# Three adjacency blocks of a two-layer graph network multiplied unsplit in float32, and a bias add moved to a later stage

### What is the reference?

```python
# layer 0
A_hat = adj + eye(4096)
d = rsqrt(sum(A_hat, axis=1))                      # 0 where the sum is not positive
g = (d[:, None] * A_hat * d[None, :]) @ x @ W.T + b
x = layernorm(x + g)
# layer 1
scale = 1 / (sum(adj, axis=1) + beta)
agg = adj @ x + beta[:, None] * x
x = layernorm(x + scale[:, None] * agg @ kernel + bias)
```

### What was edited?

Blocks (4,2), (5,3) and (5,1) join the unsplit ones: ScalarE and VectorE no longer split them, and TensorE takes the float32 block and float32 features. These features have to be kept until their last use, so panels 4, 5 and 7 share one tile `kept_y` (before, panel 7 alone had it, and 4 and 5 used the scratch tile `fold_f`), with waits that hold a panel's write until the use of the one before is over. The addition of b0 to the features of panels 4 to 7, until now done on VectorE right after their scaling, is done in the last stage of layer 0, from its seventh block on, one panel ahead of each block.

```diff
-LATE_WHOLE = {(LAST, I) for I in (0, 4, 3, 2, 1, 7)}
+LATE_WHOLE = {(LAST, I) for I in (0, 4, 3, 2, 1, 7)} | {(4, 2), (5, 3), (5, 1)}
+
+KEPT = [J for J in range(WHOLE, NP) if any(b[0] == J for b in LATE_WHOLE)]
...
-        fold_f, last_scaled = sb("fold_f", [P, B]), sb("last_scaled", [P, T * F])
+        fold_f, kept_y = sb("fold_f", [P, B]), sb("kept_y", [P, T * F])
...
+        def kept_until(J):
+
+            return 1 + max(u.index for u in [u for st in stages for u in st] + flow if u.whole and u.J == J)
...
-                y = scaled[:, t, :] if t < WHOLE else fold_f[:, :] if t < LAST else last_scaled[:, :]
+                y = scaled[:, t, :] if t < WHOLE else kept_y[:, :] if t in KEPT else fold_f[:, :]
+                if t in KEPT[1:]:
+                    vec.wait_ge(whole_used, kept_until(KEPT[KEPT.index(t) - 1]))
+                    vec.wait_ge(y_ready, KEPT[KEPT.index(t) - 1] - WHOLE + 1)
...
+                if t < WHOLE:
+                    add_bias0(t)
+
+            def add_bias0(t):
+                if t >= WHOLE:
+                    vec.wait_ge(y_ready, t - WHOLE + 1)
                 link(nc.vector.tensor_tensor(feat[:, t, :], feat[:, t, :], b0_sb[:, :], ALU.add))
...
+                if n >= 6:
+                    add_bias0(n - 6 + WHOLE)
...
-                y = scaled[:, u.J, :] if u.J < WHOLE else last_scaled[:, :]
+                y = scaled[:, u.J, :] if u.J < WHOLE else kept_y[:, :]
```

### Where does the old version spend its time?

The page is one execution under the profiler, slowest core; times in us unless marked ns, Lnnn a source line. Parts: engine busy times, 40 slices in busy tenths (PEclk is TensorE's granted clock), DMA queues, the critical chain, the costliest instruction groups (busy, mean ns, idle before and its releaser), DMA issues.

```text
span 476.2 us, 5020 instructions
## 1 busy us (share of the span) xinstructions
PE 439.8 (92%) x1760; PEld 287.4 (60%) x1760; DVE 358.2 (75%) x548; ACT 245.5 (52%) x321; POOL 38.2 (8%) x46
## 2 busy tenths in 40 slices
PE   4688979999998996999999999899999999999994
PEld 0022414344465555566786667678778888888873
DVE  0020618379699799777568779899999998999793
ACT  1000000003447037633557778868979788888871
POOL 1010101010100200020000210100010010101011
PEclk9859989999998998999999999999999999999997
DMA  8999999899995999999758778989999999997001
GB/s 340 414 418 419 423 416 420 319 420 387 421 363 200 404 418 396 408 424 420 301 193 337 276 284 326 350 297 356 365 383 366 396 374 399 355 410 293 22 1 45
DMA packets 24648, 161.43 MB, mean 339 GB/s; under 512 B 2864, under 2 KB 3376, under 8 KB 5552
## 3 DMA queue, kind: packets, MB, share of 16 engines
q1 hardware_dynamic: 23472, 159.15, 84.1%
q10 hardware_dynamic: 1152, 1.97, 1.1%
HBM read 159.01 MB, written 2.10 MB: 338 GB/s over the span
## 4 chain that ended last, share of the span: by engine, by line
PE 59%; DVE 15%; DMA 13%; SPq 4%; issue 4%; ACT 3%; POOL 0%; DVEq 0%; ACTq 0%; POOLq 0%
PE bank L840 14%; PE bank L856 14%; PE bank L858 13%; PE bank L857 13%; DVE work L576 6%; DMA blocks<-adj_in 6%; DMA staging_blocks<-adj_in 5%; DVE low_blocks L583 5%; PE bank L910 2%; DMA blocks<-rows_in 2%; SPq L352 2%; PE bank L873 2%; ACT hi_a L423 2%; DVE low_early L583 1%; PE bank L898 1%
## 5 line engine op out<-in xcount | busy, mean ns | idle before, releaser
L583 DVE TENSOR_TENSOR low_blocks<-blocks,hi_a 128x1024 fp32r<-128x1024 f32 x166 | 197.2, 1215 | 21.5 <-ACT hi_a L423 21.0
L423 ACT ACTIVATE hi_a<-blocks 128x1024 fp32r<-128x1024 f32 x166 | 166.6, 1051 | 41.9 <-PE bank L858 35.1
L856 PE MATMUL bank<-hi_a,hi_x 128*128 128x512 f32 x256 | 103.1, 403 | 2.3 <-DVE low_blocks L583 2.3
L858 PE MATMUL bank<-hi_a,lo_x 128*128 128x512 f32 x256 | 99.8, 390 | 0.0
L857 PE MATMUL bank<-low_blocks,hi_x 128*128 128x512 f32 x256 | 99.7, 390 | 0.0
L840 PE MATMUL bank<-blocks,scaled 128*128 128x512 f32 x200 | 88.2, 594 | 0.0
L840 PEld LDWEIGHTS bank<-blocks,scaled 128*128 128x128 f32 x200 | 37.6, 190 | 43.5 <-issue 42.3
L856 PEld LDWEIGHTS bank<-hi_a,hi_x 128*128 128x128 f32 x256 | 48.1, 188 | 16.3 <-DVE low_blocks L583 5.9
L857 PEld LDWEIGHTS bank<-low_blocks,hi_x 128*128 128x128 f32 x256 | 48.1, 188 | 10.1 <-issue 1.0
L858 PEld LDWEIGHTS bank<-hi_a,lo_x 128*128 128x128 f32 x256 | 48.1, 188 | 10.2
L856 PE MATMUL bank<-hi_a,hi_y 128*128 128x512 f32 x104 | 45.9, 441 | 7.2 <-DVE low_early L583 4.0
(11 more groups left out here) (98 smaller groups left out, 373.1 us busy)
## 6 DMA issues: line engine op xcount, KB each, us to landing
blocks<-adj_in SPq DMA_DIRECT2D x120, 1024.0 KB, 6.0
early_blocks<-adj_in SPq DMA_DIRECT2D x12, 1024.0 KB, 14.7
staging_blocks<-adj_in SPq DMA_DIRECT2D x5, 1024.0 KB, 11.0
blocks<-rows_in SPq DMA_DIRECT2D x5, 1024.0 KB, 8.6
late_y_blocks<-adj_in SPq DMA_DIRECT2D x4, 1024.0 KB, 6.1
feat<-x_in SPq DMA_DIRECT2D x8, 256.0 KB, 13.0
out<-work ACTq DMA_DIRECT2D x7, 256.0 KB, 3.6
late_y_blocks<-rows_in SPq DMA_DIRECT2D x1, 1024.0 KB, 16.6
```

Source lines behind the costliest of these rows:

```text
L423: nc.scalar.activation(hi_a[:, half % NHI, :], slot_of(u.load.slot)[:, h * HALF:(h + 1) * HALF], ACT.Copy).then_inc(hi_ready, 1)
L583: nc.vector.tensor_tensor(low_of(u.load.slot)[:, here], slot_of(u.load.slot)[:, here], hi_a[:, half % NHI, :].bitcast(f32), ALU.subtract). ...
L856: nc.tensor.matmul(dst[:, :], hf, ha, start=start and kk == 0, stop=False)
L858: last = nc.tensor.matmul(dst[:, :], lf, ha, start=False, stop=done)
```

### How fast was the old version?

| | us |
|---|---|
| time, median of 3 runs | 477.23 (476.98 to 479.11) |
| the profiled execution, its own time | 477.97 |
| its span in the profile | 476.2 |
| TensorE (PE) busy | 439.8 (92%) |
| VectorE (DVE) busy | 358.2 (75%) |
| ScalarE (ACT) busy | 245.5 (52%) |
| TensorE busy in 180 to 190 us of the span | 6.34 of 10 |
| TensorE busy in 190 to 200 us of the span | 10.00 of 10 |

### Did it help?

The kernel now needs 0.85% more time.

The changed kernel takes 482.03 us (median of 6 runs, 480.56 to 483.70); the kernel before took 478.33 us in the same runs (476.98 to 479.26). The ratio is 1.0085, interval 1.0056 to 1.0113: slower by 0.85%, about 4 us, where 472.6 us had been forecast.

What follows compares the result with a forecast made beforehand. The bound was when TensorE reaches stage 6's unsplit blocks (195.29 us). Of 7.7 us taken from VectorE, 4.7 us was to arrive, TensorE's extra 2.4 us already inside, giving 472.6 us, between 469.8 and 475.6.

Steps and rivals of the forecast that it cites:

- TensorE waits 9.5 us for low parts, and taking low parts from VectorE shortens that: Stages 5 and 6: TensorE waits 9.5 us in all; three low parts of 2.35 us, 7.0 us, leave VectorE.
- An unsplit block costs TensorE about 0.8 us more, 2.4 us for three: Stages 5 and 6, TensorE: unsplit block 3.5 us, split one 2.7 us; about 2.4 us more for three, falling where TensorE idles.
- The moved bias adds count as nothing: One 0.68 us add leaves stage 6's chain; in the last stage, where VectorE waits for ScalarE, the adds cost nothing.
- VectorE's later work moves up by the low parts taken out: VectorE, stages 5 and 6: one low part of 2.35 us leaves stage 5, so it ends about 2.3 us earlier; two leave stage 6.
- Transfers move up by 2.3 us, and the chunk sum at 184.85 us with them: Stage 6: transfers move up as stage 5 ends earlier, about 2.3 us; ScalarE's chunk sum comes at 182.5 us.
- The way to a slower kernel that the forecast named: Stages 5 and 6: transfers don't move, chunk waits set the pace, TensorE's 2.4 us are added, 479.6 us; slower had chance 0.05.
- Once TensorE is at the unsplit blocks behind stage 6's split ones (195.29 us before), nothing else holds it: From stage 6's last unsplit blocks TensorE works almost without a gap to the end; they start near 190.5 us, 4.7 us gained.

### Why was the prediction wrong?

**The main cause.** The changed kernel took 482.03 us instead of 478.33 because one entry of VectorE's list changed places; with that one swap undone it took 478.15 us. The change moved the low part of block (4,5) ahead of the row-sum add of block (7,5) in VectorE's list, and the load of (1,6), with every transfer behind it, waits for that add. The timeline of VectorE at the end of stage 5, before and then changed:

```profile
146.70 2.28 DVE L576 TENSOR_TENSOR work<-work,blocks 128x2048 f32<-128x2048 f32 x1
148.91 2.35 DVE L583 TENSOR_TENSOR low_blocks<-blocks,hi_a 128x1024 fp32r<-128x1024 f32 x2
151.18 2.28 DVE L576 TENSOR_TENSOR work<-work,blocks 128x2048 f32<-128x2048 f32 x1
153.38 2.35 DVE L583 TENSOR_TENSOR low_blocks<-blocks,hi_a 128x1024 fp32r<-128x1024 f32 x2
```

```profile
146.97 2.28 DVE L582 TENSOR_TENSOR work<-work,blocks 128x2048 f32<-128x2048 f32 x1
150.11 2.36 DVE L589 TENSOR_TENSOR low_blocks<-blocks,hi_a 128x1024 fp32r<-128x1024 f32 x2 [0.85 <-ACT hi_a L429]
152.38 2.29 DVE L582 TENSOR_TENSOR work<-work,blocks 128x2048 f32<-128x2048 f32 x1
```

In the first, the low part at 148.91 us is that of (4,0), the add at 151.18 us is that of (7,5), and the low part of (4,5) follows it. In the second, the low part at 150.11 us is already that of (4,5): it waits 0.85 us for ScalarE, whose high part stands behind a chunk sum, and the add of (7,5) comes after it. With a low part less to make, the add starts 1.2 us later. SyncE's queue in both, 140 to 165 us, before and then changed (waiter, whom it waited for, total, times, longest):

```profile
SPq L352 <- DVE work L576: 9.0, 1, 9.0
```

```profile
SPq L358 <- DVE work L582: 10.8, 1, 10.8
```

That is the wait of the load of (1,6) for the add. Behind it the transfers stop. The windows view (stretch us, its length, busy time of PE, PEld, DVE, ACT, POOL with counts in brackets, granted TensorE clock as a share of full speed, DMA share, GB/s), before and then changed:

```profile
150.00:155.00 5.00, 4.96 (x18) 3.27 (x18) 5.00 (x5) 4.78 (x6) 0.00 (x0) 0.96 0.19 29
155.00:160.00 5.00, 4.16 (x17) 2.13 (x16) 3.74 (x7) 0.00 (x0) 0.62 (x1) 1.00 0.94 395
```

```profile
150.00:155.00 5.00, 2.73 (x7) 0.94 (x5) 4.86 (x4) 4.81 (x6) 0.00 (x0) 1.00 0.01 3
155.00:160.00 5.00, 3.29 (x10) 2.55 (x11) 2.51 (x6) 0.00 (x0) 0.74 (x1) 0.51 0.81 301
```

The kernel before already had a standstill here (29 GB/s); the change makes it longer. From 160 us the transfers run at up to 424 GB/s, so what was not moved then cannot be made up while stage 6 waits for it: the first chunk of stage 6 is summed at 176.41 instead of 173.90 us. The Trainium skill ("DMA: Bandwidth & Descriptors", "Where 436 GB/s comes from") gives 435.2 GB/s as the ceiling of the ports; the trace agrees, as no 5 us of the changed kernel between 160 and 205 us moved more than 428 GB/s. The limit of about 358 GB/s that the same section gives for transfers from HBM does not hold in this trace.

Two runs show that it is this swap. Made alone in the kernel before, with all blocks split, it took the time to 480.10 us, a ratio of 1.0049 (1.0027 to 1.0070). Undone alone in the changed kernel, it gave 478.15 us, a ratio of 0.9992 (0.9970 to 1.0014). In the second the low part was taken one place further back than before; with the list of stage 5 exactly as before and that of stage 6 new, the kernel took 477.74 us (1.0006, 0.9985 to 1.0026). With the low parts of stage 6 alone in their old order it still took 481.37 us (1.0080). In the profile of the swap alone the delay passes on whole: (1,6) goes out 2.2 us later, VectorE's add of (2,6), loaded behind it, starts 2.3 us later, VectorE then works without a pause, and TensorE begins the unsplit blocks behind stage 6's split ones (197.57 instead of 195.29 us) and stage 7 (210.83 instead of 208.55 us) 2.3 us later.

**Point by point.**

- *TensorE waits 9.5 us for low parts, and taking low parts from VectorE shortens that.* Right: 4.0 us are left.
- *An unsplit block costs TensorE about 0.8 us more, 2.4 us for three.* Nearly right: 7.03 us for two in a row against 3.59 for one gives 3.44 us, and matmuls of split blocks start 0.23 us apart at the full clock, 2.74 us for 12; 0.7 us more, 2.1 us for three. It is not what made the kernel slower, since all three blocks stay unsplit in the kernel that has only the low part of (4,5) put back.
- *The moved bias adds count as nothing.* Right: moved alone they gave 1.0002 (0.9985 to 1.0019).
- *VectorE's later work moves up by the low parts taken out.* This is the step that failed first. It took the list as fixed, with three entries removed. The list is generated, one low part after each add, so removing one entry changes which low part stands before which add. Stage 5 lost a low part of 2.35 us and its last add came 1.2 us later.
- *Transfers move up by 2.3 us, and the chunk sum at 184.85 us with them.* Wrong in sign: that chunk sum started at 186.34 us. With the low part of (4,5) put back it started at 182.21 us, 2.6 us earlier than before, so the size was right once the order was. The way to a slower kernel that the forecast named (transfers stay, TensorE's 2.4 us are added, 479.6 us) was not what happened either: the transfers moved later, and TensorE's price was not the cause.
- *Once TensorE is at the unsplit blocks behind stage 6's split ones (195.29 us before), nothing else holds it.* Wrong, and it would have been wrong without the first error. With the low part of (4,5) put back TensorE was there at 189.41 us, 5.9 us earlier, and stage 7 still began at 208.86 us (208.55 before). The row sum of panel 6, which TensorE began at 202.15 us before without a wait, became the limit: VectorE stood 6.1 us at the low part of (5,0), which had moved ahead of the last two adds, and TensorE waited 3.1 us for the row sum. TensorE began it at 199.53 us, still 2.6 us earlier than before; the lower clock behind the wait took the rest, 9.3 us instead of 6.4 from there to stage 7. In the changed kernel as it was, this step cost as much: from the unsplit blocks (193.54 us) to stage 7 (212.72 us) it took 19.2 us, before 13.3. With the old order in both stages it was the other way round: in the profiled execution the low part of (5,0) stood behind an add that waited 3.42 us for its block. The median was 477.62 us (0.9978, 0.9951 to 1.0005); four of those ten executions, 473.18 to 475.97 us, were shorter than any of the kernel before beside them (476.55 to 479.19), but the profiled one was the longest, so what was different in those four is not known.

**The clock beside it.** In the changed kernel TensorE idled 3.98 us before the row sum of panel 5; in 155 to 160 us the granted clock was 0.51 of full speed, the lower of the two levels (1.2 of 2.4 GHz), and the unsplit block after it took 5.39 us, where the same block took 3.68 us before. The second row sum did the same: after 2.71 us idle, 0.50 was granted in 204 to 208 us, and matmuls of the next split block started 0.43 us apart instead of 0.23. From that row sum to stage 7 the same work took 9.45 us instead of 6.40. The Trainium skill ("TensorE: Matmul & The Clock Gate", "What's actually happening") describes these two levels and a fall after idling; the trace agrees. The first chunk load of stage 6, which waits for the block behind the row sum of panel 5, went out at 163.91 instead of 162.31 us. This is not what made its sum late: that load went out 8.5 us after (1,6) in the kernel before and 6.4 us after it in the changed kernel with the low part of (4,5) put back, and the sum started 20.1 us after (1,6) in both.

**What stays open.** The swap made alone in the kernel before cost 0.49%, in the changed kernel 0.85%; the intervals (1.0027 to 1.0070 and 1.0056 to 1.0113) overlap, so a part that only the two together make, such as the longer idling and its lower clock, is neither shown nor ruled out. With the swap alone the first chunk sum of stage 6 still started 20.1 us after (1,6) went out; in the changed kernel, and in those with stage 5 or stage 6 alone in its old order, it was 21.4 to 21.5 us, and where these 1.3 us come from is not known. An order in which the low part of (5,0) holds up no add and waits behind none wasn't tried.

### What carries over to other kernels?

Where a program generates the order of an engine's work, taking an entry out re-deals the rest: write down the new order before you price the change, and look for work that now stands ahead of something others wait for. An engine that runs its list in order passes every wait on to all that stands behind it, so each step is worth what waits for it, here a load and every transfer behind it, and not its own duration. When a wait is shortened, look for the next result that the same engine needs (here the row sum), and ask whether that one moves as well.

### What did the runs show of the hardware?

SyncE issued its loads in the order of its list, and the transfers ran dry while its head waited. In the changed kernel the load ahead of (1,6) went out at 143.58 us and (1,6) at 155.02; from 150 to 155 us 3 GB/s were moved, although the five blocks behind (1,6) went out within 3.3 us as soon as it had. That a VectorE add 1.2 us later would show as 2.5 us on a transfer 20 us later I had not expected; 1.2 of them are those of the load itself, the other 1.3 stay open.

Twice a wait of about 3 us at the row sum of panel 6 cost TensorE as much again behind it, by the lower clock: 9.45 us to stage 7 after 2.71 us idle in the changed kernel, 9.33 us after 3.09 us idle with the low part of (4,5) put back, 6.40 us without a wait before.
